# Feed-forward with FP4 rounding: who makes the rounding constant, who adds it, and in which order the engines go through a round

**Trace summary.** The page is one execution under the profiler, slowest core; times in us unless marked ns, Lnnn a source line. Parts: engine busy times, 40 slices in busy tenths (PEclk is TensorE's granted clock), DMA queues, the critical chain, the costliest instruction groups (busy, mean ns, idle before and its releaser), DMA issues. The chain is left out here.

```text
span 2584.1 us, 62714 instructions
## 1 busy us (share of the span) xinstructions
PE 2184.7 (85%) x22913; PEld 1490.0 (58%) x22913; DVE 2050.3 (79%) x4720; ACT 1842.6 (71%) x5097; POOL 1587.7 (61%) x1218
## 2 busy tenths in 40 slices
PE   6999999999999999899657888788788877457675
PEld 4666666666666666599635555555555555235554
DVE  4777777777778777667679898889889888789995
ACT  4777777787777777656558998999899898323232
POOL 3344444444444455334668889788888888747775
PEclk9999999999999999999879899899999989767788
DMA  3010111111100111223277888878888888300000
GB/s 91 19 23 20 23 23 23 23 23 23 23 19 14 23 26 24 84 79 95 83 140 153 161 168 166 167 153 167 168 160 165 170 168 156 62 0 17 13 17 21
DMA packets 291699, 203.45 MB, mean 79 GB/s; under 512 B 88865, under 2 KB 286018, under 8 KB 291394
## 3 DMA queue, kind: packets, MB, share of 16 engines
q1 hardware_dynamic: 287298, 191.06, 36.0%
q0 software_dynamic: 4096, 8.40, 1.1%
HBM read 167.38 MB, written 31.98 MB: 77 GB/s over the span
## 5 line engine op out<-in xcount | busy, mean ns | idle before, releaser
L1253 POOL TENSOR_TENSOR hs<-hs,c_rep 128x1024 f32<-128x1024 f32 x256 | 602.0, 2366 | 103.2 <-DVE hs L1463 98.8
L1463 DVE TENSOR_TENSOR_SCAN hs<-decay,ps_bx 128x1024 f32<-128x1024 f32 x256 | 580.6, 2274 | 39.9 <-PE ps_bx L1606 24.4
L518 ACT ACTIVATE probs<-neg_s,neg_max 128x256 f32<-128x256 f32 x1024 | 511.9, 502 | 68.0 <-DVE neg_max L609 67.6
L1391 ACT ACTIVATE decay<-rep,a_sb 128x255 f32<-128x255 f32 x1024 | 431.6, 497 | 116.6 <-DMA rep<-d_dram 99.3
L609 DVE CUSTOM_DVE_ANT_0 neg_s<-clipped,ps_rel 128x256 f32<-128x256 f32 x1024 | 368.9, 416 | 170.5 <-DVE clipped L598 140.1
L1606 PE MATMUL ps_bx<-ident_s,w_bx 128*128 128x128 f32 x2048 | 293.4, 290 | 184.2 <-ACT w_bx L1380 114.8
L526 ACT COPY probsT<-ps_T 128x512 f32<-128x512 f32 x512 | 294.8, 576 | 165.4 <-PE ps_T L771 165.4
L598 DVE TENSOR_SCALAR clipped<-ps_qk 128x1024 f32<-128x1024 f32 x256 | 312.0, 1219 | 89.8 <-PE ps_qk L747 85.2
L1606 PEld LDWEIGHTS ps_bx<-ident_s,w_bx 128*128 128x128 f32 x2048 | 248.1, 149 | 233.1 <-ACT w_bx L1380 130.9
L747 PE MATMUL ps_qk<-kT,arena 64*128 64x256 f32 x2048 | 293.8, 406 | 5.5 <-DVE clipped L598 3.5
L758 PE MATMUL ps_rel<-rel_sb,arena 64*32 64x256 f32 x8192 | 281.9, 383 | 5.9 <-POOL arena L422 5.9
(11 more groups left out here) (257 smaller groups left out, 3848.5 us busy)
## 6 DMA issues: line engine op xcount, KB each, us to landing
rep<-d_dram SPq DMA_DIRECT2D x512, 256.0 KB, 7.7
q_c<-q_dram SPq DMA_DIRECT2D x512, 8.0 KB
d_dram<-delta SPq DMA_DIRECT2D x32, 256.0 KB, 5.0
rows_by_expert<-cum SPq DMA_DIRECT2D x20, 256.0 KB, 2.3
rows<-rows_by_expert SPq DMA_DIRECT2D x20, 256.0 KB, 2.8
outputs_by_expert<-y_st SPq DMA_DIRECT2D x20, 256.0 KB
arena<-in_moe_packed_w SPq DMA_DIRECT2D x1, 4624.0 KB, 15.5
x_st<-in_attn_x SPq DMA_DIRECT2D x32, 128.0 KB, 2.1
```

Source lines behind the costliest of these rows:

```text
L518: last = nc.scalar.activation(probs[:, u % 2, n], neg_s[:, u % 2, n], ACT.Exp, scale=-1.0, bias=neg_max[:, u % 2, n:n + 1], accum_out=row_ ...
L1253: nc.gpsimd.tensor_tensor(hs[:, g % HB], hs[:, g % HB], c_rep[:, q % 3].unsqueeze(1).to_broadcast([P, CT, L]), ALU.mult).then_inc(prod_ok, 1)
L1391: last = nc.scalar.activation(decay[:, g % 4, j, 1:], rep[:, h, 4 * j + ks, 1:], ACT.Exp, scale=a_sb[:, 2, at:at + 1])
L1463: nc.vector.tensor_tensor_scan(hs[:, g % HB].rearrange("p j t -> p (j t)"), decay[:, g % 4].rearrange("p j t -> p (j t)"), ps_bx[:, g % 2] ...
```

**Timings so far.**

| what | value |
|---|---|
| median of 3 runs | 2587.28 us (2575.85 to 2589.97) |
| profiled execution: time, span | 2585.81 us, 2584.1 us |
| busy share of the span, PE / DVE / ACT / POOL | 85% / 79% / 71% / 61% |
| granted TensorE clock, mean | 0.929 |
| 2400 to 2450 us (feed-forward), DVE / POOL / PE / ACT busy | 47.99 / 38.05 / 35.66 / 13.94 us |
| two starts of GpSimd's first pass over h, one round apart | 2418.73 and 2437.28 us: 18.55 us a round |

**Computes.**

```python
def fp4_quant_dequant(x):            # blocks of 16 along the last axis
    xb = x.reshape(shape[:-1] + (shape[-1] // BLOCK, BLOCK))
    scale = jnp.max(jnp.abs(xb), axis=-1, keepdims=True) / 6.0
    scale = jnp.maximum(scale, jnp.float32(1e-12))
    xn = xb / scale
    idx = jnp.searchsorted(_MID, jnp.abs(xn))
    q = _GRID[idx] * jnp.sign(xn) * scale      # grid 0 .5 1 1.5 2 3 4 6
    return q.reshape(shape)

def fp4_linear(x, w):
    return jnp.einsum('bsk,nk->bsn', fp4_quant_dequant(x), fp4_quant_dequant(w))

gate = fp4_linear(x, w_gate)         # H = 128, I = 352
y = fp4_linear(x, w_up)
h = jax.nn.silu(gate) * y
out = _layernorm(x + fp4_linear(h, w_down))
```

**Change tried.**

- Step 6 of `fp4_scales` (the constant from the exponent) no longer runs on VectorE for x and h, but on ScalarE: `Relu(MAGIC * m - MAGIC)`, followed for x by a second pass that adds `MAGIC`. For h that `MAGIC` goes into the addition instead. The weights keep the old form.
- The addition of the constant moves from GpSimd to VectorE (`x_add`, `h_add`); GpSimd keeps the subtraction, and for x the scaling. For h, the scaling on VectorE subtracts the leftover `MAGIC`.
- GpSimd's order in a round: h of the round before, then the inverse deviation, then x. `h_add` of round r - 1 stands on VectorE after the second product of round r.
- TensorE and ScalarE: the first two products of the next round come ahead of the turn of h. x is turned one round later than before, between the third and the fourth tile's products.

The renaming of semaphores and blank lines are left out of the diff.

```diff
@@ -1666,6 +1666,7 @@
 WB = 2 * 3 * D // BK + FI // BK
 EXPONENT = 0x7F800000
 HALF_ULP_DOWN = 1.0 - 2.0 ** -23
+MAGIC = 0.75 * 2.0 ** 23
 
 
 def quantizer_buffers(sb, name, blocks, buffers=1):
@@ -1702,7 +1703,7 @@
         if step == 5:
             v.tensor_scalar(magic[:].bitcast(I32), xn[:].bitcast(I32), EXPONENT, None, ALU.bitwise_and).then_inc(done, 1)
         if step == 6:
-            v.tensor_scalar(magic[:], magic[:], 1.0, 0.75 * 2.0 ** 23, ALU.max, ALU.mult).then_inc(done, 1)
+            v.tensor_scalar(magic[:], magic[:], 1.0, MAGIC, ALU.max, ALU.mult).then_inc(done, 1)
 
 
 def fp4_ffn(nc, x_all, w_gate, w_up, w_down, out):
@@ -1731,6 +1732,7 @@
         mv = sb("mv_f", [P, QT, 2])
         rstd = sb("rstd_f", [P, 4, QT])
         cst = sb("cst_f", [P, 3, QT])
+        magic_col = sb("magic_col", [P, 2])
         ps_g = ps("ps_g", [P, 2, 512])
         ps_u = ps("ps_u", [P, 2, 512])
         ps_t = ps("ps_tf", [P, 2, QT * P])
@@ -1786,7 +1788,9 @@
                 nc.gpsimd.memset(cst[:, 0], EPS).then_inc(consts, 1)
                 nc.gpsimd.memset(cst[:, 1], -0.5).then_inc(consts, 1)
                 nc.gpsimd.memset(cst[:, 2], -1.0).then_inc(consts, 1)
-                pool.wait_ge(consts, 3)
+                nc.gpsimd.memset(magic_col[:, 0:1], MAGIC).then_inc(consts, 1)
+                nc.gpsimd.memset(magic_col[:, 1:2], -MAGIC).then_inc(consts, 1)
+                pool.wait_ge(consts, 5)
 
                 def x_round(r):
 
@@ -1794,18 +1798,14 @@
                     if not starts(r):
                         pool.wait_ge(x_turned, r)
                     xn, magic = qx["xn"][0], qx["magic"][0]
-                    nc.gpsimd.tensor_tensor(xn[:], xn[:], magic[:], ALU.add).then_inc(pool_x, 1)
-                    pool.wait_ge(pool_x, 2 * r + 1)
                     nc.gpsimd.tensor_tensor(xn[:], xn[:], magic[:], ALU.subtract).then_inc(pool_x, 1)
-                    pool.wait_ge(pool_x, 2 * r + 2)
+                    pool.wait_ge(pool_x, r + 1)
                     nc.gpsimd.tensor_tensor(x_hat[:].rearrange("p (b k) -> p b k", k=BK), xn[:].rearrange("p (b k) -> p b k", k=BK),
                                             per_block(qx["scale"][0], XB_), ALU.mult).then_inc(x_hat_ok, 1)
 
                 def h_round(r, par):
                     pool.wait_ge(h_chain, 7 * (r + 1))
                     xn, magic = qh["xn"][par], qh["magic"][par]
-                    nc.gpsimd.tensor_tensor(xn[:], xn[:], magic[:], ALU.add).then_inc(pool_h, 1)
-                    pool.wait_ge(pool_h, r + 1)
                     nc.gpsimd.tensor_tensor(xn[:], xn[:], magic[:], ALU.subtract).then_inc(h_q, 1)
 
                 def inverse_deviation(r):
@@ -1823,23 +1823,38 @@
                 x_round(1)
 
                 def body(r, par):
+                    if exists(r - 1):
+                        h_round(r - 1, 1 - par)
+                    if exists(r - 2):
+                        inverse_deviation(r - 2)
                     if exists(r + 2):
                         x_round(r + 2)
-                    if exists(r - 2):
-                        inverse_deviation(r - 2)
-                    if exists(r):
-                        h_round(r, par)
                 rounds(pool, body)
 
             @block.scalar
             def _(act):
 
+                def x_magic(r):
+                    act.wait_ge(x_chain, 7 * r + 6)
+                    magic = qx["magic"][0]
+                    nc.scalar.activation(magic[:], magic[:], ACT.Relu, scale=MAGIC, bias=magic_col[:, 1:2]).then_inc(x_magic_ok, 1)
+                    act.wait_ge(x_magic_ok, 2 * r + 1)
+                    nc.scalar.activation(magic[:], magic[:], ACT.Identity, bias=magic_col[:, 0:1]).then_inc(x_magic_ok, 1)
+
+                def h_magic(r, par):
+                    act.wait_ge(h_chain, 7 * r + 6)
+                    magic = qh["magic"][par]
+                    nc.scalar.activation(magic[:], magic[:], ACT.Relu, scale=MAGIC, bias=magic_col[:, 1:2]).then_inc(h_magic_ok, 1)
+
+                act.wait_ge(consts, 5)
+                x_magic(0)
                 act.wait_ge(w_turned, 1)
                 nc.scalar.copy(guT[:, 0], ps_g[:, 0, 0:3 * P])
                 nc.scalar.copy(guT[:, 1], ps_g[:, 1, 0:3 * P])
                 for c, (a, n) in enumerate(FC3):
                     last = nc.scalar.copy(downT[0:n, c], ps_u[0:n, 0, c * P:(c + 1) * P])
                 last.then_inc(wT_ok, 1)
+                x_magic(1)
 
                 def gates(r, tiles):
                     for t in tiles:
@@ -1871,32 +1886,46 @@
                                              bias=rstd[:, 3, t:t + 1]).then_inc(y_ok, 1)
 
                 x_turned_out(0, 0)
-                x_turned_out(1, 1)
                 gates(0, (0, 1))
 
                 def body(r, par):
                     if exists(r):
                         gates(r, (2, 3))
+                    if exists(r + 1):
+                        x_turned_out(r + 1, 1 - par)
+                    if exists(r + 2):
+                        x_magic(r + 2)
+                    if exists(r + 1):
+                        gates(r + 1, (0, 1))
                     if exists(r - 1):
                         h_turned_out(r - 1)
-                    if exists(r + 1):
-                        gates(r + 1, (0, 1))
                     if exists(r - 2):
                         normalize(r - 2, par)
-                    if exists(r + 2):
-                        x_turned_out(r + 2, par)
+                    if exists(r):
+                        h_magic(r, par)
                 rounds(act, body)
 
             @block.vector
             def _(dve):
                 def x_measure(r, steps=range(7)):
-                    if not starts(r) and 0 in steps:
+                    if not starts(r) and 1 in steps:
                         dve.wait_ge(x_hat_ok, r)
                     fp4_scales(nc, dve, x_chain, 7 * r, qx, XB_, x_all[:, bass.ds(r * QT, QT), :].rearrange("p t (b k) -> p (t b) k", k=BK),
                                limits, steps=steps)
 
+                def x_add(r):
+                    dve.wait_ge(x_magic_ok, 2 * r + 2)
+                    xn, magic = qx["xn"][0], qx["magic"][0]
+                    nc.vector.tensor_tensor(xn[:], xn[:], magic[:], ALU.add).then_inc(x_chain, 1)
+
+                def h_add(r, par):
+                    dve.wait_ge(h_magic_ok, r + 1)
+                    xn, magic = qh["xn"][par], qh["magic"][par]
+                    nc.vector.scalar_tensor_tensor(xn[:], magic[:], MAGIC, xn[:], ALU.add, ALU.add).then_inc(h_chain, 1)
+
                 dve.wait_ge(limits_ok, 2)
-                x_measure(0)
+                x_measure(0, range(6))
+                x_add(0)
                 dve.wait_ge(weights_in, 16 * W_LOADS)
                 blocks = lambda t: t[:].rearrange("p (b k) -> p b k", k=BK)
                 fp4_scales(nc, dve, w_chain, 0, qw, WB, blocks(w_raw), limits)
@@ -1908,7 +1937,8 @@
                 nc.vector.tensor_tensor(blocks(w_raw), blocks(qw["xn"][0]), per_block(qw["scale"][0], WB), ALU.mult).then_inc(w_chain, 1)
                 dve.wait_ge(w_chain, 10)
 
-                x_measure(1)
+                x_measure(1, range(6))
+                x_add(1)
 
                 def product(r, t):
                     k = r * QT + t
@@ -1925,8 +1955,8 @@
                     dve.wait_ge(h_q, r + 1)
                     if not starts(r):
                         dve.wait_ge(h_turned, 3 * r)
-                    nc.vector.tensor_tensor(h_hat[:].rearrange("p t (b k) -> p (t b) k", k=BK), qh["xn"][par][:].rearrange("p (b k) -> p b k", k=BK),
-                                            per_block(qh["scale"][par], HB_), ALU.mult).then_inc(h_hat_ok, 1)
+                    nc.vector.scalar_tensor_tensor(h_hat[:].rearrange("p t (b k) -> p (t b) k", k=BK), qh["xn"][par][:].rearrange("p (b k) -> p b k", k=BK),
+                                                   MAGIC, per_block(qh["scale"][par], HB_), ALU.subtract, ALU.mult).then_inc(h_hat_ok, 1)
 
                 def statistics(r):
                     dve.wait_ge(down_ps, r + 1)
@@ -1942,18 +1972,23 @@
 
                 def body(r, par):
 
+                    for t in range(QT):
+                        if exists(r):
+                            product(r, t)
+                        if exists(r + 2):
+                            x_measure(r + 2, (range(0, 1), range(1, 6), (), ())[t])
+                        if t == 1 and exists(r - 1):
+                            h_add(r - 1, 1 - par)
                     if exists(r):
-                        for t in range(QT):
-                            product(r, t)
-                            if exists(r + 2):
-                                x_measure(r + 2, (range(0, 2), range(2, 5), range(5, 7), ())[t])
                         h_measure(r, par, range(0, 1))
                     if exists(r - 1):
                         h_scale(r - 1, 1 - par)
                     if exists(r - 2):
```

(21 more changed lines are left out.)

**Predicted.** VectorE's own work and stalls were taken as the pace, 18.55 us a round. A net -2.2 us a round, -31 us over fourteen rounds, with perhaps -2 us in the last rounds and +1 at the start, gave 2556 us, range 2536 to 2580.

**Effect.** The edit saved 1.3% of the run time.

The kernel after takes 2550.94 us (median of 4 runs, 2547.97 to 2552.53) against 2584.69 us for the kernel before: ratio 0.9872, 95% interval 0.9841 to 0.9902, so 25 to 41 us less. The prediction of 2556 us was 5 us too high.

The account below looks back on a forecast made before the run.

Parts of the forecast that it names:

- The saving of about 2.2 us a round: Middle feed-forward rounds: work and blocking change by -2.9 us, 0.7 us is given back, leaving -2.2 us a round.
- small instructions on x no longer blocked: VectorE's scale and next small product in a round: waits for GpSimd's passes over h, about 1.6 + 2.3 = 3.9 us.
- constant of h gone: VectorE in each round: no longer makes the rounding constant of h, saving 0.89 us.
- constant of x gone: VectorE in each round: no longer makes the rounding constant of x, saving 0.35 us, estimated by size.
- addition for h and for x: VectorE in each round: gains an addition over h, 1.62 us by the equal product, and one over x, about 0.6.
- wait for the remaining GpSimd pass: VectorE ahead of the scaling of h: waiting for GpSimd's one remaining pass, part of the 0.7 us given back.
- mask of h held up by GpSimd's work on x: Each round: x's GpSimd passes now meet h's scale and normalization on VectorE, part of the 0.7 us given back.
- the 0.7 us given back: Each round: loss for the wait ahead of the scaling of h and for x's GpSimd passes meeting h's scale and normalization.
- Which instructions are blocked: VectorE beside GpSimd's large passes: two-SBUF-operand instructions wait; those reading PSUM or one operand were expected to run through.
- ScalarE has room: ScalarE, busy 13.94 of 50 us, was said to have room for about 2.6 us more a round.
- The first and the last rounds: Ends of the feed-forward: ScalarE's constants cost 1 us at the start, the last rounds gain perhaps 2 us.
- The other side: Slower case, chance 0.08: longer ring VectorE, ScalarE, VectorE, GpSimd, VectorE idles VectorE 3 us a round beyond allowance, about 2598 us.

**Why the prediction was right, and which of its terms were not.**

The main cause, as forecast: before the change, GpSimd's two passes over h, 3.17 us each, made two small VectorE instructions on x stand still for 1.60 and 2.33 us a round, and VectorE set the pace. Leaving out one of those passes in the kernel before, and changing nothing else, brought the kernel from 2585.68 us (median of 19 runs) to 2550.0 us and the round from 18.55 to 16.23 us. Putting that pass back into the kernel after, in place of VectorE's addition, made it 2600.51 us against 2550.94. In the kernel after the two small instructions last 0.18 and 0.19 us. For the 2.33 us the run without the pass is the proof. That the other 1.60 us went because the remaining pass stands elsewhere is read from the timelines; no run moved that pass alone.

The kernel with the pass simply missing is as fast as the whole change. So the rest of the change, the addition on VectorE, the constants on ScalarE and the new orders, wins nothing beyond that pass in sum: it pays for doing the addition elsewhere.

The Trainium skill's GPSIMD Engine Reference, section Specifications, says that GpSimd's interfaces to SBUF, the on-chip memory, are shared with VectorE, with contention for VectorE instructions "in a 2-port perf mode or with two SBUF inputs". The trace agrees in the small product with two SBUF inputs, 0.19 us long, that lasted 2.52 us; the mask and the constant below have one SBUF input and are blocked too.

**The saving of about 2.2 us a round** came out as 2.10 (18.55 to 16.45 us). The terms behind it were less good than their sum, and that the sum fitted is in part luck. The balance of a middle round, from the two timelines:

| term | forecast, us | measured, us |
|---|---|---|
| small instructions on x no longer blocked | -3.9 | -3.93 |
| constant of h gone | -0.89 | -0.89 |
| constant of x gone | -0.35 | -0.43 |
| scaling of h no longer held up (2.17 to 1.63) | none | -0.54 |
| idle time ahead of the first product | none | -0.36 |
| addition for h and for x | +1.62 and +0.6 | +1.62 and +0.66 |
| wait for the remaining GpSimd pass | part of 0.7 | +0.77 |
| mask of h held up by GpSimd's work on x | part of 0.7 | +1.10 |
| sum | -2.2 | -2.00 (the round: -2.10) |

The step that was mis-sized is the 0.7 us given back for the wait ahead of the scaling of h and for what GpSimd's work on x now holds up: it is 1.87 us. Two gains that the forecast left out, 0.54 and 0.36 us, covered most of that. The scaling of h had been held up by a GpSimd pass over x, and that pass now comes later in the round. The terms leave 0.10 us of the round unassigned.

**Which instructions are blocked.** The forecast named those with two SBUF operands, and let instructions pass that read PSUM or one operand. For the first products and the maximum over h that held: 0.51 and 1.62 us beside a GpSimd pass, as without one. For one-operand instructions in general it was wrong. The exponent mask of h (int32), with one SBUF operand and 0.89 us long when alone, took 1.99 us beside GpSimd's subtraction for x; the mask of x, 0.43 us long, took 3.27 us beside a pass over h. The reciprocal, also with one operand, kept its 0.35 us. The 0.25 us product that the forecast took as measured beside a quiet GpSimd ran beside GpSimd's power on four elements, which did not hold it up.

In the section on the perf-mode tier table in the Trainium skill's VectorE: DVE Perf Modes, `tensor_scalar` on fp32 in SBUF is a 2× operation and `tensor_reduce` a 1× one. The measured lengths agree: the fp32 constant takes 0.89 us for 1408 elements, as the int32 mask does, and the maximum 1.62.

**ScalarE has room.** Right: its busy time rose from 13.94 to 24.57 of 50 us. The new work is 2.92 us a round where 2.6 was forecast (1.47 for h, 0.73 and 0.72 for x), and VectorE waits for it in no middle round: the waits for the constants of h are three, 4.8 us together, in the last rounds. But the worth of this move was underrated. The forecast counted 0.89 + 0.35 us for it. With both constants back on VectorE, and all else as after, the kernel took 2581.16 us and the round 18.65 us, so the move is worth 2.2 us a round: 0.54 for x, and for h 1.63, since the instruction was held up there by GpSimd's scaling of x. The same run says more. It has the moved additions and all the new orders, and its round is as long as before (18.55). Taking the addition off GpSimd and placing its other pass elsewhere ends 3.93 us of blocking, but puts 2.28 us of additions on VectorE and new waits and blocked stretches behind them. Only with the constants off VectorE as well does the round get shorter.

**The orders.** The forecast gave them no gain. TensorE's and ScalarE's new order of products and the turn of h, alone in the kernel before, gave a ratio of 1.0006 (0.9996 to 1.0017). The 0.35 us of VectorE's idle time did vanish, and the next blocked instruction grew from 1.78 to 2.23 us, because its end was set by GpSimd's pass. Whether this order is needed in the kernel after, and what x turned a round later is worth, was not tried.

**The first and the last rounds.** The forecast had +1 us at the start and -2 us at the end. Measured in the profiles: from VectorE's first feed-forward instruction to the first subtraction for h -1.97 us. VectorE waits there for ScalarE's constants of x, 1.60 and 2.35 us, but its first product on h comes 3.92 us sooner (28.14 to 24.22 us), and from there to the subtraction it takes 1.95 us more; which edit gives which part was not tried. The last three rounds, in which the later x runs out, take 3.5 us less (46.63 to 43.12 us); behind them come +0.57 us.

**The other side.** The forecast named one case for a slower kernel, a longer ring of hand-overs that leaves VectorE idle. It did not come: its idle time in a middle round is the 0.77 us ahead of the scaling of h.

**What to carry to other kernels.**

Look for small instructions whose duration ends exactly where another engine's pass ends: their busy time is waiting, and it is won back by moving or dropping that pass, not by freeing time ahead of that end: doing so here made the held instruction longer (1.78 to 2.23 us) and the kernel no faster. When GpSimd work beside VectorE is moved, list what will run beside it in its new place by instruction type, since beside large GpSimd passes maxima, reciprocals and products with an operand in PSUM ran through here, while `tensor_scalar` and operations with two SBUF operands were held up. Price work put on the pacing engine at its length beside its neighbours: 1.63 us here, not 0.89.

**What the runs showed of the hardware.**

- A `tensor_scalar` with one operand in SBUF is held up by GpSimd as a two-operand instruction is: the int32 masks of 0.43 and 0.89 us became 3.27 and 1.99, and the fp32 constant of 0.89 us became 1.63.
- The hold works in both directions. With both started within 0.01 us, GpSimd's pass took 3.72 us instead of 3.17 and VectorE's product kept its 0.69 us, or the pass kept 3.15 and the product took 3.70. In the kernel after, GpSimd's multiplication on four elements, 0.20 us when alone, lasts 1.52 us and ends with VectorE's product (at 2407.02 and 2406.95 us). That lines up GpSimd's pass over x with the mask of h, which is then held up:

```profile
2405.33 1.62 DVE L1702 TENSOR_TENSOR qh_xn<-h_sb,qh_inv 128x1408 f32<-128x1408 f32 x1
...
2405.50 1.52 POOL L1820 TENSOR_TENSOR rstd_f<-rstd_f 128x4 f32<-128x4 f32 x1
...
2541.24 0.20 POOL L1820 TENSOR_TENSOR rstd_f<-rstd_f 128x4 f32<-128x4 f32 x1
```

- GpSimd's power on four elements (1.01 us) did not hold VectorE up: a product of 0.25 us ran beside it at full speed. These lines of the timeline of the kernel after show it:

```profile
2404.41 1.01 POOL L1818 TENSOR_TENSOR rstd_f<-rstd_f,cst_f 128x4 f32<-128x4 f32 x1
...
2405.05 0.25 DVE L1700 TENSOR_TENSOR qh_inv<-qh_inv,limits 128x88 f32<-128x88 f32 x1
```
